# Second attention's position products ahead of its loop, and other openings in the third attention and the recurrence: one change to a six-stage kernel on one core

## The chip, the cores and the metric

The kernel runs on one core of one Trainium2 chip. Five engines work beside each other: TensorE (PE, matrix products, with its weight loads shown as PEld), VectorE (DVE), ScalarE (ACT), GpSimd (POOL) and SyncE (SP, which issues transfers). Each runs its own program in order, and they wait for each other on semaphores. The metric is the device time in microseconds (us), the median of several runs.

## The reference

An image `x` of 2 x 64 x 32 x 32 goes through six stages, each added to its input after a normalization: a windowed attention, a convolution, a second attention (`L2`), a long filter, a third attention (`L3`) and a recurrence. The change touches the last two and the second attention. As the reference has them, on 1024 tokens of 64 channels:

```python
# second attention, four heads of 16
pos_attn = jnp.einsum('nm,bmd->bnd', rel, v)          # rel[n,m] = pos_w[S-1+m-n]
scores = jnp.einsum('bhnd,bhmd->bhnm', qh, kh) / jnp.sqrt(jnp.float32(hd))
scores = jnp.where(causal[None, None], scores * scores, 0.0)
self_attn = jnp.einsum('bhnm,bhmd->bhnd', jax.nn.silu(scores), vh)
...
# third attention, four heads of 32; q and k are normalized over the tokens
sim = jnp.einsum('bihd,bjhd->bhij', q, k) * SCALE
out = jnp.einsum('bhij,bjhd->bhid', jax.nn.softmax(sim, axis=-1), v)
...
# recurrence over the tokens, Wx normalized over all tokens first
yt = jax.nn.sigmoid(wx_t + yt @ Vt)
```

## The kernel before

Everything stays on the chip: channels or heads lie on 128 partitions, the 1024 tokens along them, in two halves of 512. Four accumulators `pp[0]` to `pp[3]` of 128 x 1024 are the only places where PE writes. The order on each engine is written out by hand, and an engine's instructions stand in the order of its own program.

**Second attention.** For each batch, six projections (`TASKS2`: q, k, k, q, k, k; `l2_proj`, four matmuls of 512 columns each at L631 and L632) are made on PE, passed through a SiLU on ACT (`l2_silu`, L1287), and split into a rounded part and a rest by two DVE instructions (`l2_stack`, L1730 to L1734). Batch 0's six stand ahead of the loop; batch 1's stand inside it (`STEP2`). The loop runs over 12 pieces of the score matrix per batch, two head pairs each: scores on PE (L845) into `pp[1]` and `pp[2]`, a square on ACT (L1303), one SiLU of both on ACT (L1308), a mask on DVE for pieces on the diagonal (L1781), and the product with v on PE (L855) into `acc2[b]`, which is `pp[3]` for batch 0 and `pp[0]` for batch 1. The 16 position products of a batch (`l2_positions`, L862, `POS2`) add to the same accumulator; they are spread over the 12 pieces, one or two behind each piece's scores. The first two projections alternate between `pp[0]` and `pp[3]`, so the position products of batch 0 can only begin when those are read.

**Third attention.** Eight items per batch (`ITEMS3`: q and k of four heads; `l3_item`) are projected on PE, rounded and scaled by ACT (`l3_hi`, L1398), and completed by DVE with the rests (`l3_lo`, L1889): a k item by one instruction on 64 partitions, a q item by two on 32 partitions each. Batch 0's eight items stand ahead of the loop and use the four accumulators in turn; the first scores wait for all eight (`l3_stk`), since scores go to `pp[0]` and `pp[1]`. The loop of 32 steps (two scores groups of two heads each, L1047; two exponentials on ACT, L1407; the product with v, L1074; sums, L1059 and their additions on DVE, L1902) holds batch 1's items too (`STEP3`: steps 0, 2, 4, 6, 8, 10, 12, 13), all in `pp[3]`, each waiting for the one before. Behind the loop PE, ACT and DVE each read a flag (`again3`) into a register and branch over a slow version that isn't needed here (L1087, L1412, L1929).

**Recurrence.** It is solved by seven rough sweeps (`ROUGH`) and six full ones over all tokens: PE adds the input product (`idr` times `wxh`, L1138) and the product with the sweep before (L1141), ACT takes the sigmoid (L1437). Ahead of it, DVE normalizes 1024 columns by two instructions (L1963, L1964) and clears some columns; ACT copies `idr`, `vtr` and `wxh` (L1428 to L1430) and makes the first sweep (L1432); DVE makes the rest `wxl` (L1974), and PE's first matmul waits for it (`rn_in`), though only sweep 7 reads `wxl`.

Of the kernel before, what the change touches and what calls it, by code (L numbers as in the profile page):

```python
# [7 lines left out]
ALU = mybir.AluOpType  # L8
ACT = mybir.ActivationFunctionType
AX = mybir.AxisListType  # L10
F32 = mybir.dt.float32
# [155 lines left out]
def build(nc, A, out):  # L167
    with ExitStack() as ctx:
# [142 lines left out]
        hinv3 = l4("hinv3", [P, HEADS, 2, B])  # L311
        n3 = l4("n3", [P, HEADS, 2, B])
        m3 = l4("m3", [P, 2, 4])
        one3 = l4("one3", [P, D3])
# [169 lines left out]

        ITEMS3 = [(b, h, n, (2, 3, 1, 0)[(2 * h + n) % 4] if b == 0 else 3) for b in range(B) for h in range(HEADS) for n in range(2)]
        NI3 = 2 * HEADS
# [137 lines left out]
        def _(pe):  # L624
# [200 lines left out]
            i.then_inc(S("l2_vp"), 1)  # L825

            def l2_proj(t):
                b, n, h = TASKS2[t]
                if t >= NT2:
                    pe.wait_ge(S("l2_silu"), t)  # L830
                elif t >= 2:
                    pe.wait_ge(S("l2_silu"), t - 1)
                proj(pp[3] if t < NT2 and t % 2 else pp[0], WS(n + "2", h, P), xst[b], turned=n == "q").then_inc(S("l2_pj"), 1)

# [23 lines left out]

            def l2_positions(b, a, m):

                o = N - P - m * P + a
                mm(acc2[b][:, a:a + HALF], v2p[:, m * B + b, :, :].rearrange("p h d -> p (h d)"), relp[:, o:o + HALF], start=(m == 0), stop=False,  # L862
                   skip_group_check=True)

            for t in range(NT2):
                l2_proj(t)
            def l2_centre(b, a, o):

                mm(o, K("cent128"), a2[b][:, a * HALF:(a + 1) * HALF], start=True, stop=True).then_inc(S("ln_mean"), 1)
# [12 lines left out]
            for w in range(B * NP2 + 1):  # L882
                if w < B * NP2:
                    b, k = divmod(w, NP2)
                    l2_scores(2 * w)
                    l2_scores(2 * w + 1)
                    if k == 0:

                        pe.wait_ge(S("l2_silu"), NT2 * (b + 1))
                        if b == 0:  # L890
                            pe.wait_ge(S("l2_v"), 2)
                            pe.wait_ge(S("ld_relp"), 16)
                    for a, m in POS2[len(POS2) * k // NP2:len(POS2) * (k + 1) // NP2]:
                        l2_positions(b, a, m)
                    if w in STEP2:
                        l2_proj(STEP2[w])
                if w:
                    l2_pv(2 * w - 2)
                    l2_pv(2 * w - 1)
                if w == NP2 + 3:  # L900
                    pe.wait_ge(S("l2_a"), 1)
                    for a in range(2):
                        l2_centre(0, a, pp[3][:, a * HALF:(a + 1) * HALF])
                if w == NP2 + 7:
                    ln_wait2(pe, "sq", 2)
                    ln_wait2(pe, "xc", 2)
                    for a in range(2):
                        i = l2_var(0, a, pp[3])
                    i.then_inc(S("ln_var"), 1)
                if w == B * NP2 - 1:  # L910
                    pe.wait_ge(S("l2_a"), 2)
                    l2_centre(1, 0, pp[3][:, HALF:N])
# [103 lines left out]
            def l3_item(i):  # L1016
                b, h, n, bank = ITEMS3[i]
                if i == 0:
                    pe.wait_ge(S("l3_abs"), B)
                elif i < 3:  # L1020
                    pe.wait_ge(S("l3_vt"), 3 - i)
                elif i == 3:
                    pe.wait_ge(S("l3_rep"), 1)
                    pe.wait_ge(S("l3_flag"), 1)
                else:
                    pe.wait_ge(S("l3_stk"), i if b else i - 3)
                proj(pp[bank], WS("k3" if n else "q3", h, P), xst[b]).then_inc(S("l3_pj"), 1)
# [7 lines left out]
            for i in range(1, NI3):  # L1035
                l3_item(i)
            ring = [pp[0], pp[1]]

            def l3_scores(p):
                b, a, k, hp = Q3[p]  # L1040
                if p % (len(Q3) // B) == 0:
                    pe.wait_ge(S("l3_stk"), NI3 * (b + 1))
                if p >= 2:
# [42 lines left out]
            pe.wait_ge(S("l3_o"), 2 * B)  # L1086
            with pe.If(pe.value_load(again3[0:1, 0:1], min_val=0, max_val=1) > 0):  # L1087
                for b in range(B):
# [41 lines left out]
            group_stats(2, K("pair64"))  # L1130
            pe.wait_ge(S("rn_in"), 1)

            for n in range(ROUGH + 1):
                for c in range(2):
                    o = pp[2 + n % 2][:, c * HALF:(c + 1) * HALF]
                    if n == ROUGH:
# [24 lines left out]
        def _(act):  # L1161
# [118 lines left out]
            def l2_silu(t):  # L1280
# [4 lines left out]
                if t >= 2:  # L1285
                    act.wait_ge(S("l2_stk"), t - 1)
                A_(act2[t % 2][:, :], (pp[3] if t < NT2 and t % 2 else pp[0])[:, :], ACT.Silu, bias=V("b" + n + "2", h)).then_inc(S("l2_silu"), 1)  # L1287

# [104 lines left out]
            def l3_hi(i):  # L1393
# [3 lines left out]
                act.wait_ge(S("l3_pj"), i + 1)  # L1397
                A_((k3 if n else q3)[:, b * HEADS + h, :], pp[bank][:, :], ACT.Copy, scale=n3[:, h, n, b:b + 1]).then_inc(S("l3_hi"), 1)  # L1398
            for i in range(NI3):
                l3_hi(i)  # L1400
            ring = [pp[0], pp[1]]
            for p in range(len(Q3)):
                act.wait_ge(S("l3_s"), p + 1)
                if p >= P3:
# [6 lines left out]
            act.wait_ge(S("l3_o"), 2 * B)  # L1411
            with act.If(act.value_load(again3[0:1, 0:1], min_val=0, max_val=1) > 0):  # L1412
                for b in range(B):
# [9 lines left out]

            layer_norm(3)
            group_stats(2)
            A_(tiny[:, 43:44], tiny[:, 40:41], ACT.Sigmoid)
            act.wait_ge(S("rn_zero"), 2)
            A_(idr[:, :], K("ident"), ACT.Copy)  # L1428
            A_(vtr[:, :], SM("vt"), ACT.Copy)
            A_(wxh[:, :], xn[:, :], ACT.Copy).then_inc(S("rn_hi"), 1)  # L1430
            for c in range(2):
                A_(yr[0][:, 1 + c * HALF:1 + (c + 1) * HALF], xn[:, c * HALF:(c + 1) * HALF], ACT.Sigmoid).then_inc(S("rn_y"), 1)  # L1432
            for n in range(ROUGH + FULL):
# [16 lines left out]
        def _(dve):  # L1450
# [405 lines left out]
            layer_norm(2)  # L1856

            nv.memset(one3[:, :], 1.0).then_inc(S("l3_one"), 1)  # L1858

# [13 lines left out]
            dve.wait_ge(S("l3_len"), 1)  # L1873
            nv.tensor_copy(n3[:, :, :, :].rearrange("p h n b -> p (h n b)"), pp[0][:, 0:HEADS * 2 * B]).then_inc(S("l3_rep"), 1)

# [7 lines left out]
            def l3_lo(i):  # L1883
# [3 lines left out]
                t = (k3 if n else q3)[:, b * HEADS + h, :]  # L1887
                for a, z in (((C, P),) if n else ((32, 64), (96, 128))):
                    j = nv.scalar_tensor_tensor(out=t[a:z, :], in0=pp[bank][a:z, :], scalar=n3[a:z, h, n, b:b + 1], in1=t[a:z, :].bitcast(F32),  # L1889
                                                op0=ALU.mult, op1=ALU.subtract)  # L1890
                j.then_inc(S("l3_stk"), 1)
            dve.wait_ge(S("l3_rep"), 1)
# [20 lines left out]
            def l3_divide(g):  # L1913
# [4 lines left out]
                nv.tensor_tensor(o3[:, b, a * HALF:(a + 1) * HALF], oe3[:, 0:HALF], oe3[:, HALF:N], ALU.mult).then_inc(S("l3_o"), 1)  # L1918
            for u in range(len(Q3) // 2):
                if u in STEP3:  # L1920
                    l3_lo(STEP3[u])
# [6 lines left out]
            l3_divide(len(Q3) // 2 // NB - 1)  # L1928
            with dve.If(dve.value_load(again3[0:1, 0:1], min_val=0, max_val=1) > 0):  # L1929
                for b in range(B):  # L1930
# [24 lines left out]
            dve.wait_ge(S("res"), 8)  # L1955
            nv.memset(tiny[:, 45:46], 0.0).then_inc(S("st"), 1)


# [3 lines left out]
            link(nv.tensor_tensor(tiny[:, 10:11], tiny[:, 5:6], V("rg"), ALU.mult))  # L1962
            link(nv.tensor_scalar(xc[:, :], pp[0][:, :], tiny[:, 8:9], None, ALU.subtract))  # L1963
            link(nv.tensor_scalar(xn[:, :], xc[:, :], tiny[:, 10:11], V("rb"), ALU.mult, ALU.add))  # L1964
            nv.memset(one5[:, :], 1.0)
            for t in (yr[0][:, 0:1].bitcast(F32), yr[1][:, 0:1].bitcast(F32), yf[0][:, 0:1]):
                nv.memset(t, 0.0)
            for t in dl:
                nv.memset(t[:, 0:1].bitcast(F32), 0.0)
            nv.memset(yf[1][:, 0:1], 0.0).then_inc(S("rn_zero"), 1)  # L1970
            nv.memset(tiny[:, 47:48], 0.0).then_inc(S("rn_zero"), 1)
            dve.wait_ge(S("rn_zero"), 2)
            dve.wait_ge(S("rn_hi"), 1)
            nv.tensor_tensor(wxl[:, :], xn[:, :], wxh[:, :].bitcast(F32), ALU.subtract).then_inc(S("rn_in"), 1)  # L1974
# [108 lines left out]
```

## Time and profile before

| what | before |
|---|---|
| median of 3 runs | 681.88 us (681.03, 681.88, 686.67) |
| profiled execution's own time | 679.68 us |
| its span, first to last instruction | 677.9 us |
| busy in the span: PE, DVE, ACT | 563.2, 403.3, 364.9 us |
| mean granted clock of PE | 0.891 |

Read it so: the stages follow each other, so the shares of the span are a mean over stages with different limits. What matters is who waits for whom in each stage, and PE's granted clock there (1.00 is 2.4 GHz, 0.50 is 1.2 GHz). A timeline row gives start, duration, engine, line and operands, and in brackets the idle time ahead of it with the instruction that ended it.

### The profile page before, as it was taken

The numbers are of one execution on the slowest core, as the hardware profiler recorded it, in microseconds if no ns is written. First come the engines' busy times: TensorE is split into PE (matmuls) and PEld (weight loads), VectorE is DVE, ScalarE is ACT, GpSimd is POOL, SyncE is SP. The second block draws the span as 40 slices with busy tenths as digits, with TensorE's granted clock in tenths as the row PEclk, the third lists the DMA queues.
The fourth block names the chain that finished last, engine by engine and source line by source line (L and its number), as shares of the span: only waits on it lengthen the run. The fifth ranks groups of instructions, "written<-read, shape, count | busy, mean of one in ns | idle before, by whom it ended". The sixth has DMA issues, their size and how long they took to land.

```text
span 677.9 us, 9056 instructions
## 1 busy us (share of the span) xinstructions
PE 563.2 (83%) x3548; PEld 368.2 (54%) x3548; DVE 403.3 (59%) x692; ACT 364.9 (54%) x528; POOL 83.1 (12%) x96
## 2 busy tenths in 40 slices
PE   2999987195787989998999999999668999994664
PEld 1655444171464443455899999997544433331441
DVE  6566888798455341136876666633485696663526
ACT  3566445111157999963755555521466866671373
POOL 1940513600400000000011111100000000000000
PEclk9899999596777999997899999999687999996576
DMA  8030442800400000000012222200000000000000
GB/s 298 26 142 1 141 141 76 337 1 0 151 1 0 1 0 1 1 1 0 26 43 63 64 65 65 66 20 0 1 0 1 0 1 1 1 0 4 0 0 31
DMA packets 9981, 30.02 MB, mean 44 GB/s; under 512 B 1744, under 2 KB 2512, under 8 KB 9680
## 3 DMA queue, kind: packets, MB, share of 16 engines
q1 hardware_dynamic: 8928, 28.11, 12.3%
q10 hardware_dynamic: 1008, 1.30, 0.6%
q8 instruction: 29, 0.48, 0.3%
q14 instruction: 16, 0.13, 0.1%
HBM read 28.88 MB, written 0.52 MB: 43 GB/s over the span
## 4 chain that ended last, share of the span: by engine, by line
PE 62%; DVE 23%; ACT 9%; issue 5%; DMA 1%; DVEq 0%; ACTq 0%
PE pp L977 15%; PE pp L1047 5%; PE pp L1074 4%; PE pp L862 2%; DVE q L1889 2%; PE pp L957 2%; PE pp L958 2%; PE pp L845 2%; PE pp L696 2%; PE pp L675 2%; PE pp L721 2%; PE pp L855 2%; PE pp L1059 2%; DVE xst L1522 2%; PE pp L631 2%
## 5 line engine op out<-in xcount | busy, mean ns | idle before, releaser
L977 PE MATMUL pp<-wbl,tzh 128*128 128x256 f32 x288 | 81.5, 283 | 0.0
L977 PE MATMUL pp<-wbh,tzl 128*128 128x256 f32 x288 | 81.4, 282 | 0.0
L977 PE MATMUL pp<-wbh,tzh 128*128 128x256 f32 x288 | 81.1, 282 | 0.0
L1407 ACT ACTIVATE p<-pp 128x1024 f32<-128x1024 f32 x64 | 62.1, 1022 | 29.9 <-PE pp L1047 29.9
L1358 ACT ACTIVATE wbh<-pp 128x512 fp32r<-128x512 f32 x64 | 38.1, 598 | 32.5 <-PE pp L958 32.0
L977 PEld LDWEIGHTS pp<-wbh,tzh 128*128 128x128 f32 x288 | 55.1, 191 | 0.0
L977 PEld LDWEIGHTS pp<-wbl,tzh 128*128 128x128 f32 x288 | 54.9, 191 | 0.0
L977 PEld LDWEIGHTS pp<-wbh,tzl 128*128 128x128 f32 x288 | 54.8, 190 | 0.0
L621 POOL TENSOR_TENSOR tz<-tz 128x512 f32<-128x512 f32 x16 | 21.5, 1348 | 244.5 <-DMA tz<-in_phi 244.5
L1047 PE MATMUL pp<-q,k 128*128 128x512 f32 x128 | 42.5, 448 | 6.2 <-DVE k L1889 6.0
L1824 DVE TENSOR_TENSOR wbl<-pp,wbh 128x512 fp32r<-128x512 f32 x64 | 43.5, 685 | 5.8 <-ACT wbh L1358 5.4
L631 PE MATMUL pp<-xst,wl 128*128 128x512 f32 x68 | 34.9, 514 | 12.5 <-DVE one L1858 4.7
L1047 PEld LDWEIGHTS pp<-q,k 128*128 128x128 f32 x128 | 21.3, 196 | 39.6 <-ACT p L1407 23.8
L1218 ACT ACTIVATE p<-s 128x320 f32<-128x320 f32 (+2 forms) x64 | 24.8, 452 | 32.5 <-DVE s L1557 32.5
L1303 ACT ACTIVATE g<-pp 128x1024 f32<-128x1024 f32 (+3 forms) x48 | 36.9, 804 | 6.7 <-PE pp L845 6.5
L1781 DVE TENSOR_TENSOR g<-g,cst 128x512 f32<-128x512 f32 x16 | 11.1, 693 | 48.3 <-ACT g L1308 48.3
L1814 DVE TENSOR_TENSOR tzl<-tz,tzh 128x1280 fp32r<-128x1280 f32 x16 | 23.9, 1492 | 25.1 <-ACT tzh L1345 25.0
L957 PE MATMUL pp<-ml,xst 128*128 128x256 f32 x128 | 35.2, 296 | 3.1 <-DVE xst L1522 2.3
L1544 DVE CUSTOM_DVE_ANT_0 junk<-pp,bias 128x320 f32<-128x320 f32 (+1 forms) x64 | 26.0, 461 | 19.9 <-PE pp L675 19.9
L1902 DVE TENSOR_TENSOR s<-p,p 128x1024 f32<-128x1024 f32 x30 | 35.1, 1219 | 3.1 <-ACT p L1407 2.9
L1308 ACT ACTIVATE g<-g 128x2048 f32<-128x2048 f32 (+3 forms) x24 | 35.6, 1485 | 0.8
L958 PE MATMUL pp<-mh,xst 128*128 128x256 f32 x128 | 34.9, 291 | 0.0
(334 smaller groups left out, 1229.0 us busy)
## 6 DMA issues: line engine op xcount, KB each, us to landing
spec<-in_spec SPq DMA_DIRECT2D x16, 576.0 KB, 5.1
mraw<-in_mix SPq DMA_DIRECT2D x1, 4480.0 KB, 13.5
tz<-in_phi SPq DMA_DIRECT2D x16, 256.5 KB, 3.6
tz<-in_phi SPq DMA_DIRECT2D x16, 256.0 KB, 3.1
wraw<-in_proj SPq DMA_DIRECT2D x1, 1312.0 KB, 14.8
cst<-in_cst SPq DMA_DIRECT2D x1, 971.5 KB, 12.2
relp<-in_posw SPq DMA_DIRECT2D x1, 960.0 KB, 4.5
mask<-in_mask ACTq DMA_DIRECT2D x1, 736.0 KB, 10.6
```

The lines of the kernel that those rows point to most:

```text
L631: mm(dst[:, a:a + HALF], ws[1], t, start=True, stop=False)
L957: mm(o, src, ml[:, kc, :, :, :].rearrange("p a k e -> p (a k e)"), start=True, stop=False)
L958: i = mm(o, src, mh[:, kc, :, :, :].rearrange("p a k e -> p (a k e)"), start=False, stop=True)
L977: i = mm(accs[dst][:, q * P:q * P + 2 * P], t[:, q, part * P:part * P + P], w[:, :, src, :, q, :], start=dst not in opened, stop=(k == KF ...
L1047: i = mm(ring[p % 2][:, h * HALF:(h + 1) * HALF], k3[:, g, k * P:k * P + P], q3[:, g, a * HALF:(a + 1) * HALF], start=True, stop=True)
L1074: i = mm(pp[2][D3 * h:D3 * h + D3, 0:HALF], v3[:, b, k, D3 * h:D3 * h + D3], p3[(2 * u + h // 2) % P3][:, h % 2 * HALF:h % 2 * HALF + HALF ...
L1303: A_(g2[:, u % 4, :, 0:z - a], pp[1 + u % 2][:, :].rearrange("p (j n) -> p j n", j=2)[:, :, 0:z - a], ACT.Square, scale=float(D2) ** -0.5) ...
L1308: A_(pair2(g2, w), pair2(g2, w), ACT.Silu).then_inc(S("l2_gate"), 1)
L1358: A_(w[:, PARTS * par + blk, :], ring3[q % len(ring3)], ACT.Copy).then_inc(S("st_wh"), 1)
L1407: A_(p3[p % P3][:, :], ring[p % 2][:, :], ACT.Exp).then_inc(S("l3_exp"), 1)
L1824: nv.tensor_tensor(wl[:, u, :], ring3[q % len(ring3)], wh[:, u, :].bitcast(F32), ALU.subtract).then_inc(S("st_wl"), 1)
L1902: nv.tensor_tensor(s3[:, j % 2, hp, :], p3[(4 * j + hp) % P3][:, :], p3[(4 * j + 2 + hp) % P3][:, :], ALU.add).then_inc(S("l3_add"), 1)
```

## The change

1. Second attention: the odd projections of batch 0 use `pp[2]` in place of `pp[3]`, and the 16 position products of batch 0 stand behind projections 1 to 5 (3, 3, 3, 3 and 4 of them), ahead of the loop. PE waits for v and for the table `relp` there. Batch 1's stay in the loop.
2. Third attention: a q item's fourth quarter of partitions is written as zero by ACT (its scale is `n3z`, which is `n3` with zeros there), so DVE needs one instruction for a q item; the product of the two rests, left out in this way, was made before. Two small DVE instructions (`not3`, `n3z`) come in. Batch 0's last item uses `pp[2]`, the first scores group waits for four items and the second for eight. The flag is read into registers earlier: on PE behind the items, on ACT ahead of exponential 24, on DVE at step 12.
3. Recurrence: the cleared columns, `idr` and `vtr` are made earlier; the normalization and `wxh` are made by halves, with the first sweep's halves between; PE waits for each half of `wxh`, and for `wxl` only at sweep 7.

```diff
-        ITEMS3 = [(b, h, n, (2, 3, 1, 0)[(2 * h + n) % 4] if b == 0 else 3) for b in range(B) for h in range(HEADS) for n in range(2)]
+        ITEMS3 = [(b, h, n, (2, 3, 1, 0, 2, 3, 1, 2)[2 * h + n] if b == 0 else 3) for b in range(B) for h in range(HEADS) for n in range(2)]
...
-                proj(pp[3] if t < NT2 and t % 2 else pp[0], WS(n + "2", h, P), xst[b], turned=n == "q").then_inc(S("l2_pj"), 1)
+                proj(pp[2] if t < NT2 and t % 2 else pp[0], WS(n + "2", h, P), xst[b], turned=n == "q").then_inc(S("l2_pj"), 1)
...
             for t in range(NT2):
                 l2_proj(t)
+                if t == 1:
+                    pe.wait_ge(S("l2_v"), 2)
+                    pe.wait_ge(S("ld_relp"), 16)
+                if t:
+                    for a, m in POS2[(t - 1) * 3:(t - 1) * 3 + (4 if t == NT2 - 1 else 3)]:
+                        l2_positions(0, a, m)
...
-                    for a, m in POS2[len(POS2) * k // NP2:len(POS2) * (k + 1) // NP2]:
+                    for a, m in () if b == 0 else POS2[len(POS2) * k // NP2:len(POS2) * (k + 1) // NP2]:
...
-                    pe.wait_ge(S("l3_stk"), i if b else i - 3)
+                    pe.wait_ge(S("l3_stk"), i if b else 5 if i == NI3 - 1 else i - 3)
...
+            unsafe3 = pe.value_load(again3[0:1, 0:1], min_val=0, max_val=1)
...
-                if p % (len(Q3) // B) == 0:
-                    pe.wait_ge(S("l3_stk"), NI3 * (b + 1))
+                if p % (len(Q3) // B) < 2:
+                    pe.wait_ge(S("l3_stk"), NI3 * b + NI3 // 2 * (hp + 1))
...
-            with pe.If(pe.value_load(again3[0:1, 0:1], min_val=0, max_val=1) > 0):
+            with pe.If(unsafe3 > 0):
...
-            pe.wait_ge(S("rn_in"), 1)
...
+                    if n == 0:
+                        pe.wait_ge(S("rn_hi"), c + 1)
+                    if n == ROUGH and c == 0:
+                        pe.wait_ge(S("rn_in"), 1)
...
+            link(nv.tensor_scalar(not3[:, :], K("hmask")[:, HEADS - 1:HEADS], -1.0, 1.0, ALU.mult, ALU.add))
             nv.memset(one3[:, :], 1.0).then_inc(S("l3_one"), 1)
...
+            nv.tensor_scalar(n3z[:, :, :, :], n3[:, :, :, :], not3[:, :], None, ALU.mult).then_inc(S("l3_rep"), 1)
...
-                for a, z in (((C, P),) if n else ((32, 64), (96, 128))):
...
+                a, z = (C, P) if n else (D3, C)
...
+            for c in HALVES:
+                link(nv.tensor_scalar(xc[:, c], pp[0][:, c], tiny[:, 8:9], None, ALU.subtract))
+                nv.tensor_scalar(xn[:, c], xc[:, c], tiny[:, 10:11], V("rb"), ALU.mult, ALU.add).then_inc(S("rn_zero"), 1)
```

On PE, second attention, from the last projection of batch 0 (L631, L632) to the first scores (L845). Before:

```order
L631 MATMUL pp<-xst_52,wl 128x512 [waits l2_silu]
L632 MATMUL pp<-xst_52,wh 128x512
L631 MATMUL pp<-xst_52,wl 128x512
L632 MATMUL pp<-xst_52,wh 128x512
L845 MATMUL pp<-q_101,k_102 128x512 [waits l2_vb,l2_stk]
L845 MATMUL pp<-q_101,k_102 128x512
L845 MATMUL pp<-q_101,k_102 128x512 [waits l2_stk]
L845 MATMUL pp<-q_101,k_102 128x512
L862 MATMUL pp<-relp,v2p 128x512 [waits ld_relp,l2_v,l2_silu]
```

The same place on PE in the changed kernel, where L633 and L634 are the projection, L832 the position product and L853 the scores:

```order
L832 MATMUL pp<-relp,v2p 128x512 x3
L633 MATMUL pp<-xst_52,wl 128x512 [waits l2_silu]
L634 MATMUL pp<-xst_52,wh 128x512
L633 MATMUL pp<-xst_52,wl 128x512
L634 MATMUL pp<-xst_52,wh 128x512
L832 MATMUL pp<-relp,v2p 128x512 x4
L853 MATMUL pp<-q_101,k_102 128x512 [waits l2_vb,l2_stk]
L853 MATMUL pp<-q_101,k_102 128x512
L853 MATMUL pp<-q_101,k_102 128x512 [waits l2_stk]
L853 MATMUL pp<-q_101,k_102 128x512
```

The position products have moved from behind the first scores to ahead of them, and all 16 are through before the loop's first instruction.

On PE, third attention, from the last item of batch 0 to the first scores (L1047). Before:

```order
L631 MATMUL pp<-xst_52,wl 128x512 [waits l3_stk]
L632 MATMUL pp<-xst_52,wh 128x512
L631 MATMUL pp<-xst_52,wl 128x512
L632 MATMUL pp<-xst_52,wh 128x512
L1047 MATMUL pp<-q_121,k_122 128x512 [waits l3_stk]
L1047 MATMUL pp<-q_121,k_122 128x512 x3
L1047 MATMUL pp<-q_121,k_122 128x512 [waits l3_exp]
```

The same place in the changed kernel, with the read of the flag at L1042 and the scores at L1053:

```order
L634 MATMUL pp<-xst_52,wh 128x512
L1042 TENSOR_LOAD again_146
L1042 ISA x2
L1053 MATMUL pp<-q_121,k_122 128x512 [waits l3_stk]
L1053 MATMUL pp<-q_121,k_122 128x512
L1053 MATMUL pp<-q_121,k_122 128x512 [waits l3_stk]
L1053 MATMUL pp<-q_121,k_122 128x512
L1053 MATMUL pp<-q_121,k_122 128x512 [waits l3_exp]
```

The read of the flag has come in ahead of the scores, and the second scores group has a wait of its own.

On ACT, ahead of the recurrence's sweeps. Before (L1166 is the square root, L1426 the load of the sigmoid's table):

```order
L1166 ACTIVATE tiny<-tiny 128x1 [waits gn_e]
L1426 ACT_TABLE_LOAD
L1426 ACTIVATE tiny<-tiny 128x1
L1428 ACTIVATE idr<-cst 128x128 [waits rn_zero]
L1429 ACTIVATE vtr<-small 128x128
L1430 ACTIVATE wxh<-xn 128x1024
L1432 ACTIVATE yr_145<-xn 128x512 x2
```

In the changed kernel the part behind the table's load reads:

```order
L1441 ACT_TABLE_LOAD
L1441 ACTIVATE tiny<-tiny 128x1
L1444 ACTIVATE wxh<-xn 128x512 [waits rn_zero]
L1445 ACTIVATE yr_147<-xn 128x512
L1444 ACTIVATE wxh<-xn 128x512 [waits rn_zero]
L1445 ACTIVATE yr_147<-xn 128x512
```

The two copies have gone ahead of the square root, and `wxh` and the first sweep alternate by halves.

## Rows read from the trace of the kernel before

**Rows 1.** Windows, second attention: stretch, length, busy PE, PEld, DVE, ACT, POOL, PEclk, DMA.

```profile
196.10:202.70 6.60, 3.84 (x15) 2.09 (x13) 5.07 (x6) 4.60 (x5) 0.00 (x0) 1.00 0.00 0
202.90:213.00 10.10, 6.22 (x13) 3.70 (x13) 7.40 (x8) 5.56 (x5) 0.00 (x0) 0.50 0.00 0
213.20:254.70 41.50, 38.84 (x186) 17.68 (x184) 16.15 (x19) 37.80 (x40) 0.00 (x0) 1.00 0.00 0
```

**Rows 2.** Timeline of ACT, second attention, batch 0.

```profile
195.42 1.04 ACT L1278 ACTIVATE v2p<-act 128x1024 f32<-128x1024 f32 x1
...
211.61 1.91 ACT L1308 ACTIVATE g<-g 128x2048 f32<-128x2048 f32 x1
214.10 1.02 ACT L1303 ACTIVATE g<-pp 128x1024 f32<-128x1024 f32 x1 [0.57 <-PE pp L845]
...
236.00 1.02 ACT L1303 ACTIVATE g<-pp 128x1024 f32<-128x1024 f32 x1 [0.88 <-PE pp L845]
...
254.70 1.99 ACT L1303 ACTIVATE g<-pp 128x1024 f32<-128x1024 f32 x2 [1.23 <-PE pp L845]
```

**Rows 3.** Chain of waits, second attention: start, time in the chain, instruction.

```profile
210.52 1.71 PE pp L862 x2
...
213.60 0.48 PE pp L845 x2
...
217.71 1.72 PE pp L862 x4
...
219.66 0.24 PE pp L632
```

**Rows 4.** Timeline of DVE, third attention's opening.

```profile
490.63 0.17 DVE L1865 TENSOR_SCALAR inv<-inv 128x4 f32<-128x4 f32 x1 [2.63 <-ACT inv L1387]
...
495.05 2.58 DVE L1889 SCALAR_TENSOR_TENSOR q<-pp,n,q 32x1024 fp32r<-32x1024 f32 x2 [0.54 <-ACT q L1398]
497.67 1.29 DVE L1889 SCALAR_TENSOR_TENSOR k<-pp,n,k 64x1024 fp32r<-64x1024 f32 x1
```

**Rows 5.** Timeline of PE, third attention: the loop's first scores, and later waits for DVE.

```profile
510.83 2.07 PE L1047 MATMUL pp<-q,k 128*128 128x512 f32 x4 [5.99 <-DVE k L1889]
513.16 2.13 PE L1047 MATMUL pp<-q,k 128*128 128x512 f32 x4 [0.26 <-ACT p L1407]
...
553.99 0.51 PE L631 MATMUL pp<-xst,wl 128*128 128x512 f32 x1 [0.82 <-DVE k L1889]
...
564.00 2.19 PE L1059 MATMUL pp<-s,one 128*32 128x512 f32 x8 [0.67 <-DVE s L1902]
```

**Rows 6.** Windows, third attention, columns as in rows 1.

```profile
503.30:516.80 13.50, 7.25 (x16) 4.14 (x14) 7.35 (x6) 5.67 (x6) 0.00 (x0) 0.50 0.00 0
516.90:542.80 25.90, 25.90 (x154) 10.61 (x153) 17.86 (x15) 20.66 (x21) 0.00 (x0) 1.00 0.00 1
```

**Rows 7.** Timeline of DVE and ACT in the loop of the third attention.

```profile
543.65 2.58 DVE L1889 SCALAR_TENSOR_TENSOR q<-pp,n,q 32x1024 fp32r<-32x1024 f32 x2
...
550.43 1.94 ACT L1407 ACTIVATE p<-pp 128x1024 f32<-128x1024 f32 x2 [1.80 <-PE pp L1047]
```

**Rows 8.** Instructions of line L1087 on PE's sequencer: duration in ns, start in us.

```profile
L1087 PEldq TENSOR_LOAD <-again x1: 492/492/492, 615.9 to 615.9; - x1
...
L1087 PEldq COMPARE_BRANCH  x1: 3691/3691/3691, 616.8 to 616.8; - x1
```

**Rows 9.** Timelines of PE, DVE and ACT around the recurrence's start.

```profile
649.41 0.80 PE L1138 MATMUL pp<-wxh,idr 128*128 128x512 f32 x1 [6.67 <-DVE wxl L1974]
...
644.21 1.28 DVE L1963 TENSOR_SCALAR xc<-pp,tiny 128x1024 f32<-128x1024 f32 x1
645.53 0.81 DVE L1964 TENSOR_SCALAR xn<-xc,tiny,vec 128x1024 f32<-128x1024 f32 x1
...
646.99 1.04 ACT L1430 ACTIVATE wxh<-xn 128x1024 fp32r<-128x1024 f32 x1
```

**Rows 10.** Windows, recurrence, columns as in rows 1.

```profile
630.00:653.30 23.30, 12.58 (x36) 9.34 (x36) 10.52 (x27) 8.65 (x16) 0.00 (x0) 0.50 0.00 0
```

## The prediction on record

> **What bounds the kernel now.** The table of busy times says PE first, but each of the three places that the change touches is an opening, where PE waits, so I read the timelines of PE, ACT and DVE there, then the windows with the granted clock, then the chain of waits.
>
> Ahead of the second attention's loop PE makes six projections and waits between them for ACT and DVE. Inside batch 0's loop the reader is to see ACT: it is busy 37.8 us of 41.5 [rows 1], and its idle gaps ahead of a square are 0.57 and 0.88 us, ended by PE's scores [rows 2]. The largest gap, 1.23 us at the loop's turn to batch 1 [rows 2], stands behind the split of batch 1's last projection on DVE, not behind position products. So the loop is ACT's, and what leaves PE there can only close gaps.
>
> The third attention opens on DVE: from 495.05 on it runs without a break, 2.58 us for a q item and 1.29 for a k item, four of each, and PE's first scores wait 5.99 us for the last [rows 4, 5]. From 516.9 to 542.8 PE is busy without a gap [rows 6]. At 543.65 DVE takes over again: q and k items, additions and a division stand in one chain, and PE waits for it at 553.99 and 564.00 [rows 5, 7]. Behind that loop PE reads the flag (0.49 us) and branches (3.69 us) [rows 8]. The recurrence opens on a chain DVE, ACT, DVE, and PE's first matmul waits 6.67 us for `wxl` [rows 9].
>
> **The change part by part.** All sums are made against the profiled execution's own 679.68 us.
>
> *Second attention, +3.4 us.* The block can start once v is there, when ACT ends at 195.42 + 1.04 = 196.46 [rows 2]; PE has just ended projection 1. From there PE has 16 products and four projections in one row. Two products take 1.72 us at the full clock, and one alone 1.71 at the lower one [rows 3]. I take the full clock: it was granted from 196.1 to 202.7, and fell to 0.50 only behind pauses in which PE had no work [rows 1]; now there are none. So 16 x 0.86 = 13.8, and four projections of four matmuls at 0.24 each [rows 3] are 3.8: PE is through at 214.05. ACT and DVE finish the last split at about 213.6 (the last projection is done at 210.6, then one SiLU and two DVE instructions, 3 us), so they are hidden by the block. The first scores take 0.48 [rows 3], two squares about 0.95 each, and the first SiLU of the loop starts at 216.4 in place of 211.61 [rows 2]: 4.8 us later. The loop without position products gives back the gap of 0.57, some 0.6 of the 0.88 (PE then waits for the gate of the piece before) and small ones: 1.4. Net +3.4. Bounds: +1.4, if every ACT gap of batch 0 closes (3.4 us); +8, if the lower clock lasts for part of the block. Batch 1's products stay where they were and cost the same. The transfer of the table `relp` is issued behind the convolution, ahead of the layer normalization, so that wait is free.
>
> *Third attention's opening, -6.2 us.* DVE has eight instructions of 1.31 with their gaps, 10.5 us, so the last item is ready at 505.5 and not at 510.8: -5.3. PE, ACT and the new accumulator for the last item keep up: the item projected last waits for DVE's fifth instruction (501.6), needs about 1.2 us on PE and 1.1 on ACT, and DVE wants it at 504.2. Since the first scores group waits for four items only, it and its exponential lie ahead of 505.5; behind it stands one group, half of the 2.07 us, and the wait of 0.26 for an exponential is gone [rows 5]: -1.3. Against this, `not3` and `n3z` each put one small DVE instruction on the path, 0.17 us and a link [rows 4]: +0.4. PE's read of the flag lies between the last item and 505.5 and costs nothing; without that cover, 0.9. The clock was low from 503.3 to 516.8 [rows 6], and I let it be low for as much work as before. Bounds: -4.5, if it stays low for longer, and -7.
>
> *Third attention's loop, -2.6 us.* In the chain from 543.65 to the wait at 564.00 two q items stand, and each loses one of its two instructions, 1.29 us [rows 7]. What is late next is ACT's last k item. ACT's read of the flag falls into an idle time of 1.80 us [rows 7]; DVE's starts while its addition runs. Bounds: 0, if ACT or the read of the flag takes the place, and -2.6, since no more leaves the chain.
>
> *The flag, -0.9 us.* From the last output to the branch PE spends 615.9 to 616.8 on reading; the branch itself took 3.69 us and stays, as PE must still wait for the output ahead of it [rows 8]. The Trainium skill, "Advanced Engine Details and Errata", section Control Flow Timing, gives about 108 ns for a compare-and-branch. By that figure nearly all of the wait of some 4.7 us would be the read, and its hoisting would be worth about 4.5 us (an estimate from that page). The trace disagrees, with 3691 ns for this branch. "Runtime: NRT & Kernel Launch", section Instruction fetch mechanics, says that a taken branch out of the fetched window must first fetch its target; the row agrees, since a long body is jumped over. Bounds by the rows: -0.5 and -0.9.
>
> *Recurrence, -3.0 us.* The first half of the normalization ends half of 1.28 + 0.81 behind 644.21, near 645.4, its `wxh` half at about 646.0 (half of 1.04) [rows 9]. PE then starts at 646.05 and not at 649.41: 3.35 us. ACT still makes the first sweep's second half, until 647.7, which costs 0.35. `wxl` (1.2 us on DVE) is through at 648.5, long ahead of sweep 7. The moved copies and clearings fall where ACT and DVE wait for the layer normalization. PE runs at the lower clock to 653.3 [rows 10]; if it stays there for as long behind the new start, nothing else changes. Bounds: -2.3 and -3.4.
>
> Sum: 3.4 - 6.2 - 2.6 - 0.9 - 3.0 = -9.3, so 670.4 us for an execution like the profiled one. The median before lies 2.2 above that execution, so I forecast 681.88 - 9.3, **672.5 us**.
>
> **The rivals.**
>
> *Slower: the block of position products runs at the lower clock.* A product then takes 1.71 [rows 3], and the block ends at 196.46 + 16 x 1.71 + 4 x 1.72 = 230.7, not 214.05: 16.6 us more, 689 us. Each microsecond of the block at 0.50 costs half a microsecond, so about 19 of them turn the sign. For it: the clock fell to 0.50 inside this very stretch [rows 1]. Against: it fell behind pauses. The Trainium skill, "TensorE: Matmul & The Clock Gate", Part 1, says that activity releases the throttle and idling brings it back; by that rule this rival falls, and the trace agrees so far (1.00 from 196.1 on).
>
> *The loop was PE's after all.* Then 13.8 us leave it for an opening that is 4.8 longer: the second attention gives -9.0, not +3.4, and the total is 660 us. Against: ACT's 37.8 of 41.5 us.
>
> *The third attention gives less.* The lower clock stays longer behind the first scores (-4.7, not -6.2), and the loop's chain goes over from DVE to ACT, which has to make the same exponentials (0, not -2.6): 676.6 us. For it: ACT's exponentials and the item's rounding stand in the same chain.
>
> *The read was the stall behind the loop*, as by the page's figure: with the wait of 4.7 us nearly gone the total is 669 us. Against: the branch's own row.
>
> **How the numbers follow.** Forecast 0.64 (its own range 669.5 to 676), less from the third attention 0.22, the read 0.05, the slower rival 0.05, the loop on PE 0.04. The range 668 to 678 takes in the first three, and leaves out the two far ones and the ends of the bounds, under 2 in 10. About 1%, 6.8 us, is what a measurement here can tell from no change: faster by more means under 675.1. That is 0.60 of the forecast, 0.05 of the third rival, and 0.09 of the two fast ones, 0.74. Slower by over 1% is the clock's rival and a little for mishaps, 0.06; the rest, 0.20, is within 1%.
>
> **What would show it.** Second attention: PE without a gap from about 193 to 214 at clock 1.00, the loop's first SiLU near 216.4, batch 0's loop shorter by some 1.4 from there. Wrong: a clock of 0.50 there, or a loop that shortens by more than 4. Third attention: the last of eight DVE instructions of 1.29 some 5 us sooner behind the first than before, the first exponential ahead of it, and the waits for DVE at steps 10 to 14 shorter. Behind it: a branch of 3.7 us right at the last output. Recurrence: PE's first matmul about 3.4 us sooner behind the square root.

## The result and the profile after

| what | before | after |
|---|---|---|
| median of 13 runs each | 682.3 us (680.39 to 686.67) | 678.62 us (675.0 to 681.82) |
| ratio, 95% interval | 1 | 0.9935 (0.991 to 0.9959) |
| profiled execution's own time, and its span | 679.68, 677.9 us | 676.84, 675.0 us |
| busy PE, DVE, ACT | 563.2, 403.3, 364.9 us | 566.8, 393.4, 364.1 us |
| mean granted clock of PE | 0.891 | 0.890 |

The kernel became 3.7 us faster where 9.3 were forecast, and 678.62 lies above the range's end of 678. The ratios here and below are worked out from undisturbed runs alone and are not quotients of the medians, which take in all runs, so the two can differ a little.

First the second attention. Windows of the changed kernel, columns as in [rows 1]; they answer to that group.

```profile
195.90:213.90 18.00, 18.00 (x51) 9.39 (x50) 11.83 (x13) 6.66 (x7) 0.00 (x0) 1.00 0.00 0
216.40:219.60 3.20, 1.10 (x6) 0.56 (x10) 0.69 (x1) 3.20 (x3) 0.00 (x0) 1.00 0.00 0
219.80:223.00 3.20, 3.20 (x13) 2.08 (x7) 1.98 (x2) 3.17 (x4) 0.00 (x0) 0.50 0.00 0
223.20:250.30 27.10, 17.96 (x101) 8.36 (x100) 8.58 (x10) 26.26 (x27) 0.00 (x0) 1.00 0.00 1
250.50:253.70 3.20, 3.20 (x13) 0.88 (x12) 1.70 (x3) 1.43 (x1) 0.00 (x0) 0.50 0.00 0
253.90:257.20 3.30, 1.87 (x15) 0.82 (x13) 0.67 (x2) 3.22 (x5) 0.00 (x0) 1.00 0.00 0
257.40:260.30 2.90, 2.31 (x11) 1.30 (x12) 2.84 (x4) 0.90 (x2) 0.00 (x0) 0.50 0.00 0
```

The block of position products (first row) ran without a gap at the full clock, as the likeliest case had it. But inside batch 0's loop, where PE had the full clock from 213.2 on before [rows 1], there are now three stretches at 0.50. ACT's timeline shows what that does; it answers to [rows 2], with L1317 the SiLU and L1312 the squares.

```profile
195.06 1.04 ACT L1287 ACTIVATE v2p<-act 128x1024 f32<-128x1024 f32 x1
...
216.34 1.91 ACT L1317 ACTIVATE g<-g 128x2048 f32<-128x2048 f32 x1
...
239.36 1.02 ACT L1312 ACTIVATE g<-pp 128x1024 f32<-128x1024 f32 x1 [0.61 <-PE pp L853]
...
253.94 0.60 ACT L1312 ACTIVATE g<-pp 128x512 f32<-128x512 f32 x1 [2.01 <-PE pp L853]
...
260.37 1.94 ACT L1312 ACTIVATE g<-pp 128x1024 f32<-128x1024 f32 x2 [2.04 <-PE pp L853]
```

From the start of v2p (ACT's SiLU of v, read by the position products) to the loop's first SiLU it is 21.28 us in place of 16.19 (+5.09; forecast +4.8). From there to batch 1's first squares it is 44.03 in place of 43.09 (+0.94; forecast -1.4). The first gap of [rows 2] is gone and the second fell from 0.88 to 0.61, as meant; but the last one grew from 1.23 to 2.04, and one of 2.01 stands where the kernel before had 0.49:

```profile
249.08 0.60 ACT L1303 ACTIVATE g<-pp 128x512 f32<-128x512 f32 x1 [0.49 <-PE pp L845]
```

Those two grew by 0.81 + 1.52 = 2.33 us, and without that the loop would be 1.39 shorter. This is the forecast's 1.4 in sum; but of its named gaps only 0.57 and 0.27 closed, and the rest are smaller ones, so that it comes out so exactly is partly luck. PE's own timeline says what it did around the places where the clock fell:

```profile
219.19 1.70 PE L863 MATMUL pp<-g,v2h 128*32 128x512 f32 x8 [2.10 <-DVE g L1794]
...
249.77 0.50 PE L633 MATMUL pp<-xst,wl 128*128 128x512 f32 x1 [3.02 <-ACT act L1296]
...
257.99 1.19 PE L863 MATMUL pp<-g,v2h 128*32 128x256 f32 x8 [1.47 <-DVE g L1794]
259.12 2.07 PE L853 MATMUL pp<-q,k 128*128 128x512 f32 x4
```

It stood idle, waiting for ACT and DVE, and then made the scores that ACT waits for at half speed: four of them take 2.07 us, where two matmuls of the same shape took 0.48 in [rows 3].

The third attention's opening: DVE, then PE around the first scores (L1053), answering to [rows 4, 5].

```profile
502.81 1.28 DVE L1904 SCALAR_TENSOR_TENSOR q<-pp,n,q 32x1024 fp32r<-32x1024 f32 x1 [0.62 <-ACT q L1407]
504.12 1.29 DVE L1904 SCALAR_TENSOR_TENSOR k<-pp,n,k 64x1024 fp32r<-64x1024 f32 x1
...
512.31 1.29 DVE L1904 SCALAR_TENSOR_TENSOR k<-pp,n,k 64x1024 fp32r<-64x1024 f32 x1 [0.33 <-ACT k L1407]
```

```profile
509.41 0.50 PE L633 MATMUL pp<-xst,wl 128*128 128x512 f32 x1 [1.43 <-DVE q L1904]
...
510.93 1.05 PE L1053 MATMUL pp<-q,k 128*128 128x512 f32 x2
513.66 2.08 PE L1053 MATMUL pp<-q,k 128*128 128x512 f32 x4 [1.68 <-DVE k L1904]
...
518.85 1.65 PE L1080 MATMUL pp<-p,v 128*32 128x512 f32 x8
520.43 0.73 PE L1053 MATMUL pp<-q,k 128*128 128x512 f32 x2
```

Eight DVE instructions end at 513.60, 10.8 us behind the first; 10.5 were forecast. From the first projection (489.28) to the scores of step 1 (520.43) it is 31.15 us, before 36.25: 5.1 gained, 6.2 forecast.

Its loop, DVE and then ACT, answering to [rows 7]:

```profile
557.57 1.28 DVE L1904 SCALAR_TENSOR_TENSOR q<-pp,n,q 32x1024 fp32r<-32x1024 f32 x1
562.30 1.29 DVE L1904 SCALAR_TENSOR_TENSOR k<-pp,n,k 64x1024 fp32r<-64x1024 f32 x1 [3.46 <-ACT k L1407]
```

```profile
556.42 1.11 ACT L1407 ACTIVATE q<-pp,n3z 128x1024 fp32r<-128x1024 f32 x1
559.32 1.94 ACT L1419 ACTIVATE p<-pp 128x1024 f32<-128x1024 f32 x2 [1.79 <-PE pp L1053]
561.15 1.12 ACT L1407 ACTIVATE k<-pp,n 128x1024 fp32r<-128x1024 f32 x1
```

The loop, from the scores of step 1 to the last sums, gave 1.6 us and not 2.6 (89.92 to 88.31): DVE is through with the second q item sooner, but then waits 3.46 us for ACT, whose k item stands behind two exponentials. Last the branch, answering to [rows 8], and PE's first matmul of the recurrence, answering to [rows 9]:

```profile
L1093 PEldq COMPARE_BRANCH  x1: 3923/3923/3923, 616.8 to 616.8; - x1
```

```profile
646.29 0.79 PE L1147 MATMUL pp<-wxh,idr 128*128 128x512 f32 x1 [3.52 <-ACT wxh L1444]
```

The branch stayed. The wait for `wxl` is gone, and from the first work behind the branch to the end it is 54.17 us in place of 57.32.

Taken together, the changed kernel's profiled span is 2.90 us shorter. The second attention's opening and loop make +5.09 and +0.94, the third attention's -5.10 and -1.61, the stretch from its last sums to the work behind the branch -0.66, and all behind that -3.15. The rest lies where the code is all but the same: -0.36 ahead of v2p, and +1.95 from the first squares of batch 1 to the third attention.

### The profile page after: what moved, and what is told of

It reads as the page before. It is cut to its first block, busy times and chain, and to the rows that moved or that the text cites. A ratio compares the mean times of both kernels' runs of the same rounds, so it can differ in the third digit from the quotient of the medians.

```text
span 675.0 us, 9054 instructions
## 1 busy us (share of the span) xinstructions
PE 566.8 (84%) x3548; PEld 371.4 (55%) x3548; DVE 393.4 (58%) x687; ACT 364.1 (54%) x529; POOL 83.4 (12%) x96
## 3 DMA queue, kind: packets, MB, share of 16 engines
q1 hardware_dynamic: 8928, 28.11, 12.3%
## 4 chain that ended last, share of the span: by engine, by line
PE 65%; DVE 18%; ACT 9%; issue 6%; DMA 1%; DVEq 0%; ACTq 0%
PE pp L982 15%; PE pp L1053 5%; PE pp L1080 4%; PE pp L832 4%; ACT g L1312 3%; PE pp L962 2%; PE pp L963 2%; PE pp L698 2%; PE pp L633 2%; PE pp L1065 2%; PE pp L677 2%; PE pp L723 2%; PE pp L863 2%; PE pp L853 2%; PE pp L634 2%
## 5 line engine op out<-in xcount | busy, mean ns | idle before, releaser
L1053 PE MATMUL pp<-q,k 128*128 128x512 f32 x128 | 42.7, 448 | 1.9 <-DVE k L1904 1.7
L1053 PEld LDWEIGHTS pp<-q,k 128*128 128x128 f32 x128 | 21.4, 196 | 35.7 <-ACT p L1419 24.2
L1312 ACT ACTIVATE g<-pp 128x1024 f32<-128x1024 f32 (+3 forms) x48 | 36.6, 803 | 8.0 <-PE pp L853 7.9
L633 PE MATMUL pp<-xst,wl 128*128 128x512 f32 x68 | 32.6, 480 | 9.7 <-DVE one L1872 4.6
L1317 ACT ACTIVATE g<-g 128x2048 f32<-128x2048 f32 (+3 forms) x24 | 35.6, 1485 | 0.8
```

What stands on the lines that cost most here:

```text
L633: mm(dst[:, a:a + HALF], ws[1], t, start=True, stop=False)
L1053: i = mm(ring[p % 2][:, h * HALF:(h + 1) * HALF], k3[:, g, k * P:k * P + P], q3[:, g, a * HALF:(a + 1) * HALF], start=True, stop=True)
L1312: A_(g2[:, u % 4, :, 0:z - a], pp[1 + u % 2][:, :].rearrange("p (j n) -> p j n", j=2)[:, :, 0:z - a], ACT.Square, scale=float(D2) ** -0.5) ...
L1317: A_(pair2(g2, w), pair2(g2, w), ACT.Silu).then_inc(S("l2_gate"), 1)
```

## The experiments

The theory after the result: part 1 costs more than forecast, partly because PE, unloaded, loses its clock in the loop; parts 2 and 3 do nearly what was said. The rivals put the loss elsewhere.

**The parts one by one.** Part 1 alone on the kernel before (the main lines of the edit):

```diff
+                if t:
+                    for a, m in POS2[(t - 1) * 3:(t - 1) * 3 + (4 if t == NT2 - 1 else 3)]:
+                        l2_positions(0, a, m)
```

> The kernel before with part 1 alone: batch 0's position products ahead of the second attention's loop. Theory: moving them costs 5 us at the loop's start and, since PE has too little left to do in batch 0's loop, its granted clock falls to 0.50 there and the loop gets longer by about 1 us and not shorter; so +6 us against before, up to +8 if the stages behind begin at another place of the clock's steps (688 to 690 us). First SiLU of the loop some 4.7 us later, first squares of batch 1 some 5.7 later. Rival A (the second attention gave +3.4 as forecast, and what is missing was lost in the third attention alone): +3.4, about 685.5. Rival B (part 1 is worth something, the loop is shorter): 0 or less.

689.36 us against 682.45, ratio 1.010 (1.0076 to 1.0124): 6.9 us slower. The forecast's +3.4 is outside the interval. First SiLU 21.59 us behind v2p, loop 43.30. The clock fell to 0.50 three times in this loop too, but it is only 0.2 us longer than before's 43.09, not about 1 as this theory had it.

Parts 2 and 3 without part 1, measured twice:

> The changed kernel with part 1 undone: only the third attention's and the recurrence's parts. Theory: the second attention is as before, so the time is that of the changed kernel less 6 to 8 us: 9 to 11 us under before, 671 to 673. Rival A (second attention +3.4): 3.4 under the changed kernel, 675. Rival B (part 1 brings something): above the changed kernel.

> Parts 2 and 3 without part 1 once more, as the first measurement ran from 666 to 684 us. From the parts measured alone (7.8 and 3.5 us): 11.3 us under before, about 671. Rival (part 1 is needed for the others to give this): over 675.

First 675.89 us with runs from 666.42 to 684.47, ratio 0.981 (0.9766 to 0.9854); then 669.98 against 682.95, ratio 0.9797 (0.9757 to 0.9837). Undoing part 1 makes the changed kernel faster by about 1.4%.

Part 3 alone (`rn_hi` by halves, clearings and copies moved), and part 2 alone:

> The kernel before with part 3 alone (the recurrence's opening). Theory: from PE's first work behind the third attention's branch to PE's first matmul of the recurrence 25.5 us in place of 28.9, and 3.0 to 3.4 us less in all, about 679. Rival (the lower clock lasts past the sweeps' start and takes it back): 1 us or less, 681 to 682, with the rough sweeps longer by as much as the first matmul comes sooner.

> The kernel before with part 2 alone (the third attention). Theory: from its first projection to the scores of step 1 it takes 5.1 to 5.9 us less, as the lower clock lasts longer behind the first scores; from there to the last sums 1.6 less, since ACT's last k item takes DVE's place; and 0.7 less at the branch. Together 7.4 to 8.2, about 674.5. Rival (as forecast: 6.2, 2.6 and 0.9): 9.7, about 672.7. Rival (part 2 gives little when the second attention doesn't shift it): 3 or less, 679.5.

Part 3: 678.97 against 682.43, ratio 0.9953 (0.9927 to 0.9979), 3.5 us; from PE's first work behind the branch to the recurrence's first matmul 25.68 us. Part 2: 674.62, ratio 0.9896 (0.981 to 0.9983), 7.8 us. The three alone add up to 6.9 - 7.8 - 3.5 = -4.4 us, against the -3.7 measured together: within the intervals, of which part 2's is wide (1.2 to 13 us), no disturbance between them can be told, and part 1 is what eats the gain. In part 2's own trace its three stretches give 5.3, 1.7 and 1.2 us, 8.2 together, as the theory had it; by the time alone the forecast's 9.7 isn't excluded.

**How many products fit ahead.** The changed kernel with ten ahead and six in the loop, twice, and the same on the kernel before without parts 2 and 3:

```diff
-                    for a, m in POS2[(t - 1) * 3:(t - 1) * 3 + (4 if t == NT2 - 1 else 3)]:
+                    for a, m in POS2[(0, 0, 2, 4, 5, 6)[t]:(0, 2, 4, 5, 6, 10)[t]]:
```

> The changed kernel with ten of batch 0's position products ahead of the loop (2, 2, 1, 1 and 4 behind projections 1 to 5), where PE waits anyway, and six left in the loop. Theory: the loop's first SiLU starts at about 212, as before, and some of the small gaps close; if the clock stays at 1.00 in the loop the time is that without part 1 or 1 to 2 us less (670 to 672); if it falls to 0.50 there, as with all sixteen moved, 1 us more than without part 1 (672 to 673). Rival (the loss is not at the loop's start): as the changed kernel, 678.

> The changed kernel with ten products ahead once more, beside parts 2 and 3 alone and the changed kernel on one chip. Theory: 1 to 2 us under parts 2 and 3 alone, since the loop has lost ten products and starts no later (its 43.1 us became 41.6 before), and 6 to 7 under the changed kernel: 670 to 671.5. Rival (with ten ahead the second attention only breaks even): as parts 2 and 3 alone.

> The kernel before with ten of batch 0's products ahead of the loop and nothing else of the change. Theory: 1 to 1.5 us less than before, about 681, with the first SiLU of the loop where it was and 41.6 us from there to batch 1's squares; with all sixteen it was 7 us more. Rival (the order of the accumulators or the earlier wait costs too): above before.

671.49 us, ratio 0.9844 (0.9811 to 0.9878), then 671.67, 0.9858 (0.9811 to 0.9905); ten alone 682.77 against 682.95, 0.9993 (0.9962 to 1.0024). From v2p to the first SiLU 16.13, 16.47 and 17.03 us: ten products fit into waits that PE has anyway, and the other six cost 6 x 0.86 = 5.2 us, which is what the opening grew by. But ten gave no gain that can be measured. On the kernel before, the interval (2.6 us less to 1.6 more) tells the theory's 1 to 1.5 us neither from nothing nor from a loss; what failed is its loop, 43.19 us there and not 41.6. The loop took 41.60 us in the first execution, at clock 1.00 throughout, and 43.00 and 43.19 in the others, where it fell to 0.50 once. The window of the second, first SiLU to batch 1's squares:

```profile
211.80:254.70 42.90, 33.06 (x164) 14.78 (x164) 16.01 (x19) 38.97 (x40) 0.00 (x0) 0.96 0.00 0
```

**Is it the clock?** The changed kernel, with products of zero weights, which add nothing to the result, where the position products stood in the loop (twice); and ten ahead, six in the loop, and ten of zeros beside them:

```diff
+                        else:
+                            o = N - P - m * P + a
+                            mm(acc2[0][:, a:a + HALF], zero2[:, :], relp[:, o:o + HALF], start=False, stop=False, skip_group_check=True)
```

> The changed kernel, and in batch 0's loop, where the position products stood before, 16 products of the same size with a table of zeros as weights, which add nothing to the result. It gives PE its old work in the loop back without giving back the delay. Theory (the lower clock makes the loop longer): the granted clock is 1.00 throughout batch 0's loop, and from its first SiLU to the first squares of batch 1 it takes 43.1 us as before or a little less, not 44.0; so about 1 us less than the changed kernel, though it works more. If the clock's place also costs the stages behind, up to 3 us less. Rival (the clock is not what made the loop longer): 44 us or more there, and a time like the changed kernel's or above it.

> The changed kernel with 16 products of zero weights in the loop, once more, to see whether its 3 us under the changed kernel hold. Theory: clock 1.00 in batch 0's loop, 42.4 us there, and about 675.5. Rival (the first measurement was chance): 678 to 679.

> The changed kernel with ten products ahead, six in the loop, and ten products with zero weights in the loop beside them, so that PE has as much to do there as before. Theory (the clock's fall is what keeps the shortened loop from giving): from the first SiLU to batch 1's squares 42 to 42.4 us at clock 1.00, the opening 16.2 to 17, and a time 1 us or more under ten ahead without them, 669.5 to 671. Rival (clock immaterial): as ten ahead, 671.6, or above.

> The changed kernel itself, on the chip of the two others: 678 to 679 by all runs so far. If its loop is at the lower clock again in the second attention (44 us from its first SiLU to the squares of batch 1, not under 43), the clock's fall there belongs to the kernel and not to the one execution profiled first.

With 16 of zeros: 675.39 us, ratio 0.9876 (0.9843 to 0.9908), and 674.44, 0.989 (0.9852 to 0.9929). The changed kernel again: 678.92, 0.9944 (0.9923 to 0.9965). So PE does 16 products more, for nothing, and the kernel is 3.2 to 4.5 us faster by the medians. The loop accounts for 1.6 to 2.2 of that; where the rest comes from isn't shown. Window and ACT's timeline of the second kernel with zeros (L1318 the squares):

```profile
216.60:258.90 42.30, 38.81 (x185) 17.65 (x183) 16.08 (x19) 39.23 (x40) 0.00 (x0) 1.00 0.00 1
```

```profile
253.34 0.60 ACT L1318 ACTIVATE g<-pp 128x512 f32<-128x512 f32 x1 [0.49 <-PE pp L855]
...
258.96 1.99 ACT L1318 ACTIVATE g<-pp 128x1024 f32<-128x1024 f32 x2 [1.23 <-PE pp L855]
```

The clock is 1.00, the two gaps are 0.49 and 1.23 again, and the loop takes 42.40 us in both. All six profiled executions with 16 ahead and no zeros had stretches at 0.50 in this loop and took 43.30 to 45.12; the repeat of the changed kernel has a mean clock of 0.90 there, and 44.57 us. The five executions with the second attention as before took 43.09 to 43.81, three of them with the lower clock lasting further into the loop. The repeat's window:

```profile
219.20:263.70 44.50, 30.15 (x153) 14.07 (x154) 16.88 (x20) 39.00 (x40) 0.00 (x0) 0.90 0.00 0
```

ACT is as busy in both windows (39.2 and 39.0 us); what differs is how long it waits. Ten ahead with zeros: 669.8 against 683.37, ratio 0.9814 (0.9776 to 0.9852), opening 16.16, loop 41.89 at clock 1.00. It is about as fast as parts 2 and 3 alone; both beat before and the changed kernel, and their intervals do not tell them apart. Nor do they tell it from ten ahead without zeros, so what the clock is worth with ten ahead is seen in the loop alone: 41.89 and 41.60 us at 1.00, 43.00 and 43.19 where it fell.

**The third attention's terms.** One execution each. The flag read behind the loop again; the first scores waiting for all eight items again; and the last k item ahead of its step's scores on PE and of the two exponentials on ACT:

```diff
-            with pe.If(unsafe3 > 0):
+            with pe.If(pe.value_load(again3[0:1, 0:1], min_val=0, max_val=1) > 0):
...
-                if p % (len(Q3) // B) < 2:
-                    pe.wait_ge(S("l3_stk"), NI3 * b + NI3 // 2 * (hp + 1))
+                if p % (len(Q3) // B) == 0:
+                    pe.wait_ge(S("l3_stk"), NI3 * (b + 1))
...
+                if p == 28:
+                    l3_hi(STEP3[13])
```

> The changed kernel, with the flag read behind the third attention's loop on PE, ACT and DVE, as before. Tells whether the early reads cost something in the loop. Theory (the read lies beside other work): from the scores of step 1 to the last sums 88.3 us, as in the changed kernel; from the last sums to PE's next work 0.7 to 0.9 more (12.7 in place of 12.06). Rival (the reads on ACT and DVE are what kept the loop from giving 2.6): 87.3 in the loop.

> The changed kernel, whose first scores of the third attention wait for all eight items, as before. Tells what the split of that wait brings. By the forecast's step 1.3 us: from the first projection to the scores of step 1 32.4 us in place of 31.15. By the rival (ACT makes its two exponentials one behind the other anyway, and PE is at the lower clock): under 0.7.

> The changed kernel with the third attention's last k item ahead of its step's scores on PE and ahead of their two exponentials on ACT. Theory (ACT's two exponentials ahead of that item are what took the place of the second DVE instruction): DVE's last k item about 1 us sooner and the loop, from the scores of step 1 to the last sums, 87.3 in place of 88.3 us. Rival (the sums that wait for DVE's additions set the pace, or the scores come later by as much): 88.3 or more.

The late read: 673.04 us; from the last sums to PE's next work 12.90 us, not 12.06, and the loop 88.20 against 88.31: the early read is worth 0.84 us and costs nothing in the loop. One wait: 679.79 us; the opening takes 31.51, not 31.15, at nearly the same mean clock (0.79 and 0.78): the split is worth 0.36 us, not 1.3 (0.3 to 0.6 against the six executions with the split at this clock, 30.93 to 31.22). The k item first: 679.9 us, but the loop takes 87.29 us, the whole forecast 2.6 less than before's 89.92. DVE's timeline there:

```profile
561.22 1.28 DVE L1908 SCALAR_TENSOR_TENSOR q<-pp,n,q 32x1024 fp32r<-32x1024 f32 x1
564.94 1.29 DVE L1908 SCALAR_TENSOR_TENSOR k<-pp,n,k 64x1024 fp32r<-64x1024 f32 x1 [2.44 <-ACT k L1409]
```

It waits 2.44 us where it waited 3.46. So ACT's two exponentials had taken DVE's place. The single times of these three runs are not compared: they differ by what the clock did in other stages.

The opening's length follows the clock too. The windows from the first projection to the scores of step 1, the changed kernel and the one with the late reads:

```profile
489.30:520.40 31.10, 26.26 (x104) 17.97 (x104) 14.81 (x22) 21.55 (x26) 0.00 (x0) 0.78 0.00 1
```

```profile
488.50:517.90 29.40, 24.05 (x104) 17.15 (x104) 14.51 (x21) 21.25 (x26) 0.00 (x0) 0.88 0.00 1
```

At 0.88 it takes 29.5 us, 6.7 less than before; at 0.78, 5.1 less. It isn't the late read: the second kernel with ten ahead reads early and takes 29.55 at 0.88.

## Why the prediction was wrong, step by step

- **Second attention, opening: right.** +4.8 forecast, +5.09 to +6.1 in the two executions of the changed kernel. In the first the block ran at the full clock, and the rival with the whole block at the lower clock came in neither. In the repeat the block began while the clock was still low, and the opening is a microsecond longer.
- **Second attention, loop: this step failed.** "The loop without position products gives back ... 1.4" took PE's clock in the loop for given. The gaps closed as said, worth 1.4, but with 16 products gone PE idles between pieces, the clock falls to 0.50, and the scores that ACT waits for come late. The loop got 0.9 to 1.5 us longer than before's 43.09 in the two executions of the changed kernel. With zeros in the products' place the clock stays and the loop is 0.7 shorter, so for the loop the fall of the clock is shown as the cause, not only argued. The prediction weighed the clock only inside the block. The Trainium skill, "TensorE: Matmul & The Clock Gate", Part 1, says that activity releases the throttle and idling brings it back; I used that rule to rule out the rival in the block, where it holds, and did not apply it to the place from which the work was taken, where the trace agrees with it (idle for 3.02 us ahead of 249.77, 0.50 from 250.5 on).
- **The net of part 1**: forecast +3.4, measured alone +6.9 (5.2 to 8.5 by its interval). In that kernel's trace, which is only 4.2 us longer than before's, opening and loop make +5.6. Where the code is the same, the stretch with the filter stage is 2.2 longer there and the part behind the branch 2.3 shorter, each with the clock (see below), so what lies between 5.6 and 6.9 isn't placed.
- **Third attention, opening: mechanism right, size off by 1.1 us.** It lies within the bounds given (-4.5 to -7). The sum's 1.3 for the split wait was too much: 0.36. DVE's row took 10.8 us for 10.5. The clock moves this stretch by more than either: where it is low for a shorter time the opening gives 6.7.
- **Third attention, loop: half of it.** -1.6 for -2.6. "What is late next is ACT's last k item" named the successor, but its cost was put at nothing; the kernel with that item first shows it to be 1.0 us. It was a bound of the range, and part of the rival "gives less".
- **The flag: right.** -0.84 by the late read, -0.9 forecast. Over all executions the stretch from the last sums to PE's next work takes 11.5 to 12.1 us with the early read and 12.3 to 12.9 with the late one, 0.86 apart in the mean. The branch took 3.92 us, so the 108 ns of the Trainium skill, "Advanced Engine Details and Errata", Control Flow Timing, do not hold for it, and the rival that the read was the stall falls; what PE's branch spends that time on isn't shown.
- **Recurrence: right.** -3.15 in the trace, -3.5 alone, -3.0 forecast. The clock moves this opening too: from the first work behind the branch to the first matmul the old one takes 28.9 us at 0.56 and 26.6 at 0.63, the new one 25.5 to 25.9 at 0.57 and 23.5 to 24.3 at 0.64. At like clock it gives 3.0 to 3.4 or 2.3 to 3.1.
- **The rival that the loop was PE's** falls: the loop did not get shorter by any of the 13.8 us taken from PE.

The misses of part 1 (3.5) and part 2 (9.7 forecast, 7.8 measured) make 5.4 us, part 3 gave 0.5 back; the sum of the parts measured alone is -4.4, and its distance of 0.7 to -3.7 lies within their intervals. The range failed because its upper end took in the third attention's loss but not a costlier second attention beside it.

## What to carry to other kernels

Work moved out of a loop that another engine bounds is free only as far as the place it goes to has waits to hold it: count those waits first (here ten products of 16). And look at the engine that is unloaded: when PE idled in this loop, the matmuls that the other engine waits for got slower, so leaving it its work, or even giving it useless work, can be the faster choice. Where an instruction leaves a chain of several engines, cost the next one by its place in its own engine's order, not by its duration.

## What the runs showed of the hardware

Useless products made a kernel faster by 3.2 to 4.5 us, as above. And stages with the same code differ between executions with the granted clock: from batch 1's last SiLU in the second attention to the third attention's first projection, a stretch that the change leaves alone but for one small DVE instruction, it is 188.7 to 194.0 us over all profiled executions. The windows of the repeat of the changed kernel, and of parts 2 and 3 alone:

```profile
301.10:489.90 188.80, 177.40 (x1339) 165.11 (x1337) 113.47 (x164) 89.49 (x141) 16.96 (x13) 0.95 0.13 37
```

```profile
295.10:489.00 193.90, 182.82 (x1339) 169.39 (x1338) 113.38 (x164) 89.45 (x141) 17.26 (x13) 0.91 0.12 36
```

DVE and ACT are as busy in both, PE is 5.4 us busier, at a clock of 0.91 in place of 0.95. The Trainium skill, "TensorE: Matmul & The Clock Gate", Part 1, says that the point at which the clock changes varies from run to run. The two profiled executions of the changed kernel fit that: 191.2 us at 0.93 and 188.9 at 0.95 in this stretch. So a difference of 1 to 2 us in one stage between two profiled executions is no evidence for a change until the clock there is compared. Nothing shows that part 1 makes a low clock at the filter stage likelier: the five executions with the second attention as before took 189.5 to 194.0 us here, the six with all 16 products ahead and no zeros 188.7 to 193.8.
